# Attention with second key tiles for three of four heads, and the mask addition split between GpSimd and VectorE

**Trace summary.** How to read it: one execution, slowest core, us unless ns; L and a number is a source line. 1 busy time by engine, 2 the same in 40 slices (tenths; PEclk the granted TensorE clock), 3 DMA queues, 4 the chain that set the end, 5 groups by cost and what they waited for, 6 DMA issues and landing times. The chain is left out here.

```text
span 4636.3 us, 102094 instructions
## 1 busy us (share of the span) xinstructions
PE 4245.8 (92%) x36474; PEld 3347.5 (72%) x36474; DVE 2772.4 (60%) x5394; ACT 2199.3 (47%) x3131; POOL 2648.4 (57%) x1000
## 2 busy tenths in 40 slices
PE   3687997999999999998989989778999999999998
PEld 1344885878878787886878778666787788877886
DVE  5554334878878787886868868563444443334433
ACT  3322114878878787886868868521111111111111
POOL 2043005999989999998989989570000016116412
PEclk9587998999999999999999999889999999999999
DMA  6345558899898989989898898571100012002100
GB/s 241 133 163 181 213 208 299 310 305 331 307 322 310 328 313 312 331 305 290 315 293 315 303 301 315 195 241 49 55 27 27 36 54 93 28 34 86 63 33 28
DMA packets 336579, 937.98 MB, mean 202 GB/s; under 512 B 43410, under 2 KB 141714, under 8 KB 266836
## 3 DMA queue, kind: packets, MB, share of 16 engines
q1 hardware_dynamic: 326884, 904.50, 57.0%
q0 software_dynamic: 9584, 32.25, 2.2%
HBM read 808.70 MB, written 127.93 MB: 202 GB/s over the span
## 5 line engine op out<-in xcount | busy, mean ns | idle before, releaser
L896 POOL TENSOR_TENSOR unit<-unit,mask 128x2048 f32<-128x2048 f32 x512 | 2085.3, 4125 | 423.8 <-DMA unit<-in_bias 365.2
L1045 DVE CUSTOM_DVE_ANT_0 unit<-score_ps,unit 128x1024 f32<-128x1024 f32 x1024 | 1213.3, 1223 | 466.5 <-PE score_ps L917 403.8
L988 ACT ACTIVATE unit<-unit,neg_max 128x2048 f32<-128x2048 f32 x512 | 1028.0, 2008 | 18.7 <-DVE neg_max L1052 18.7
L932 PE MATMUL turn_ps<-eye,unit 128*128 128x128 f32 x8192 | 1021.3, 279 | 1.2 <-ACT probs_t L995 0.9
L932 PEld LDWEIGHTS turn_ps<-eye,unit 128*128 128x128 f32 x8192 | 925.6, 143 | 108.9 <-issue 49.0
L995 ACT COPY probs_t<-turn_ps 128x512 f32<-128x512 f32 x1280 | 720.8, 585 | 343.8 <-PE turn_ps L932 343.8
L1532 PE MATMUL ff_fp<-ff_ht,w 128*128 128x512 f32 x3072 | 764.7, 397 | 26.3 <-DVE ff_ht L1639 16.9
L1544 PE MATMUL ff_acc<-w,ff_hid 128*128 128x512 f32 x3072 | 758.5, 396 | 0.0
L917 PE MATMUL score_ps<-k_stack,q_stack 128*128 128x512 f32 x2048 | 631.7, 431 | 119.6 <-DMA k_stack<-k_dram 101.6
L1532 PEld LDWEIGHTS ff_fp<-ff_ht,w 128*128 128x128 f32 x3072 | 574.5, 188 | 170.1 <-DVE ff_ht L1639 17.2
L1544 PEld LDWEIGHTS ff_acc<-w,ff_hid 128*128 128x128 f32 x3072 | 576.9, 188 | 140.4 <-issue 0.3
(11 more groups left out here) (200 smaller groups left out, 3111.4 us busy)
## 6 DMA issues: line engine op xcount, KB each, us to landing
unit<-in_bias SPq DMA_DIRECT2D x512, 1024.0 KB, 7.2
mask<-mask_dram SPq DMA_DIRECT2D x128, 512.0 KB, 4.9
q_stack<-q_dram SPq DMA_DIRECT2D x512, 64.0 KB, 3.1
k_stack<-k_dram SPq DMA_DIRECT2D x128, 256.0 KB, 14.6
mask_dram<-mask_bf SPq DMA_DIRECT2D x32, 512.0 KB, 3.6
x2t<-x2t_dram SPq DMA_DIRECT2D x16, 1024.0 KB, 7.6
q_dram<-qk_parts SPq DMA_DIRECT2D x32, 512.0 KB, 2.8
k_dram<-qk_parts SPq DMA_DIRECT2D x32, 512.0 KB, 2.7
```

Of the source, the lines that this page charges most:

```text
L896: nc.gpsimd.tensor_tensor(unit[u][:], unit[u][:], mask[r % 2][:], ALU.add).then_inc(unit_masked, 1)
L932: last = nc.tensor.transpose(at[:, kk * P:(kk + 1) * P], src[:, keys], keep.eye[:])
L988: nc.scalar.activation(unit[u][:], unit[u][:], ACT.Exp, bias=neg_max[:, u:u + 1], accum_out=total[:, t, h:h + 1]).then_inc(exp_done, 1)
L1045: nc.vector.tensor_tensor_reduce(out=unit[u][:, cols], in0=score_ps[half][:], in1=unit[u][:, cols], scale=1.0, scalar=LOWEST, op0=ALU.add, ...
```

**Timings so far.**

| what | value |
|---|---|
| time, median of 3 runs (lowest to highest) | 4633.51 us (4616.57 to 4638.69) |
| the profiled execution's own time, and its span | 4637.98 us, 4636.3 us |
| TensorE busy, share of the span | 4245.8 us, 92% |
| GpSimd busy | 2648.4 us, 57% |
| VectorE busy | 2772.4 us, 60% |
| ScalarE busy | 2199.3 us, 47% |
| mean granted clock of TensorE | 0.951 |
| bytes moved | 937.98 MB, mean 202 GB/s |

**Computes.**

```python
q = (x @ Wq + bq).reshape(B, S, N_HEAD, HEAD_DIM).transpose(0, 2, 1, 3)
k = (x @ Wk + bk).reshape(B, S, N_HEAD, HEAD_DIM).transpose(0, 2, 1, 3)
v = (x @ Wv + bv).reshape(B, S, N_HEAD, HEAD_DIM).transpose(0, 2, 1, 3)
scores = jnp.einsum('bhqd,bhkd->bhqk', q / math.sqrt(HEAD_DIM), k)
scores = scores + attention_bias                  # (2, 16, 2048, 2048) float32
scores = jnp.where(src_mask, -jnp.inf, scores.astype(jnp.float32))
probs = jax.nn.softmax(scores, axis=-1).astype(v.dtype)
ctx = jnp.einsum('bhqk,bhkd->bhqd', probs, v)
```

**Patch.** The heads 0 to 2 get a second key tile, and groups use the two in turn; the next group's keys for them are requested at the blocks 4, 7 and 10 of a group. Head 3 keeps one tile, requested in the last block after its scores. GpSimd adds the mask to columns 0 to 1791, and VectorE, ahead of its additions of the scores, to the last 256 columns. TensorE's one loop over pairs of blocks becomes a loop over pairs of groups with loops over pairs of blocks in it, and SyncE's loop goes over pairs of groups.

```diff
+    POOLED = 7 * 256
+    AHEAD = 3
+    K_AT = (4, 7, 10)
-        kst = [sb(f"k_stack{h}", [P, S], F32R) for h in range(HG)]
+        kst = [[sb(f"k_stack{h}_{par}", [P, S], F32R) if par == 0 or h < AHEAD else None for h in range(HG)] for par in range(2)]
+        kst[1][AHEAD:] = kst[0][AHEAD:]
...
-                def group(g, first, last):
+                def group(g, par, first, last):
                     for r in range(NB):
                         s = g * NB + r
...
+                        if r in K_AT and not last:
+                            load_k(sp, g + 1, K_AT.index(r), 1 - par)
                         for h in range(HG):
+                            if r == NB - 1 and h == 1 and not last:
+                                for late in range(AHEAD, HG):
+                                    sp.wait_ge(score_ready, (s * HG + late + 1) * 2)
+                                    load_k(sp, g + 1, late, 1 - par)
...
                                 sp.wait_ge(unit_masked, s * HG + HG)
+                                sp.wait_ge(tail_masked, s * HG + HG)
                                 load_mask(sp, to_g, to_r, r % 2)
-                            if not last:
-                                ahead = (r - (NB - 1)) * HG + h
-                                if -3 <= ahead < 1:
-                                    sp.wait_ge(score_ready, ((g * NB + NB - 1) * HG + ahead + 3 + 1) * 2)
-                                    load_k(sp, g + 1, ahead + 3)
...
-                group(0, True, False)
-                with sp.Fori(1, B * NHG - 1) as g:
-                    group(g, False, False)
-                group(B * NHG - 1, False, True)
+                group(0, 0, True, False)
+                with sp.Fori(0, B * NHG // 2 - 1) as pair:
+                    group(pair * 2 + 1, 1, False, False)
+                    group(pair * 2 + 2, 0, False, False)
+                group(B * NHG - 1, 1, False, True)
...
-                    nc.gpsimd.tensor_tensor(unit[u][:], unit[u][:], mask[r % 2][:], ALU.add).then_inc(unit_masked, 1)
+                    nc.gpsimd.tensor_tensor(unit[u][:, 0:POOLED], unit[u][:, 0:POOLED], mask[r % 2][:, 0:POOLED], ALU.add).then_inc(unit_masked, 1)
...
-                            last = mm(at, qst[t][:, h, :], kst[h][:, cols], start=True, stop=True)
+                            last = mm(at, qst[t][:, h, :], kst[par][h][:, cols], start=True, stop=True)
...
+                def pairs(g, par, first):
+                    with pe.Fori(first, NB // 2) as it:
+                        for j in range(NU):
+                            slot(it * 2 + g * NB, g, par, j, False, False)
                 for j in range(NU):
-                    slot(0, j, True, False)
-                with pe.Fori(1, BLOCKS // 2) as it:
-                    for j in range(NU):
-                        slot(it * 2, j, False, False)
+                    slot(0, 0, 0, j, True, False)
+                pairs(0, 0, 1)
+                pairs(1, 1, 0)
+                with pe.Fori(1, B * NHG // 2) as gp:
+                    for par in range(2):
+                        pairs(gp * 2 + par, par, 0)
...
+                def mask_tail(s, t, h):
+                    u = t * HG + h
+                    dve.wait_ge(bias_loaded[u], (s // 2) * 16 + 16)
+                    if h == 0:
+                        dve.wait_ge(m_loaded[t], (s // 2) * 16 + 16)
+                    nc.vector.tensor_tensor(unit[u][:, POOLED:], unit[u][:, POOLED:], mask[t][:, POOLED:], ALU.add).then_inc(tail_masked, 1)
...
                     if half == 0:
                         dve.wait_ge(unit_masked, n + 1)
+                    else:
+                        dve.wait_ge(tail_masked, n + 1)
...
                     if not end:
+                        mask_tail(s0 + j // HG, (j // HG) % 2, j % HG)
                         for half in range(2):
                             add(s0 + j // HG, (j // HG) % 2, j % HG, half)
```

More of the change, by code:

```diff
@@ L803, in attend @@
         v_loaded = [k.sem(f"at_v_loaded{c}") for c in range(4)]
-        unit_masked, score_ready = k.sem("at_unit_masked"), k.sem("at_score_ready")
+        unit_masked, tail_masked, score_ready = k.sem("at_unit_masked"), k.sem("at_tail_masked"), k.sem("at_score_ready")
         added = [k.sem(f"at_added{n}") for n in range(2)]
@@ L826, in load_bias, with load_k @@
             sp.dma_start(unit[u][:], bias_rows[ds((g * HG + h) * S + r * P, P), :]).then_inc(bias_loaded[u], 16)
-        def load_k(sp, g, h):
+        def load_k(sp, g, h, par):
             for a in range(4):
-                sp.dma_start(kst[h][a * DH:(a + 1) * DH, :].bitcast(F32),
+                sp.dma_start(kst[par][h][a * DH:(a + 1) * DH, :].bitcast(F32),
                              scr.k[a % 2, ds((g % NHG) * P + h * DH, DH), ds((g // NHG) * S, S)]).then_inc(k_loaded[h], 16)
@@ L874, in _ @@
                         if r == 0:
-                            load_k(sp, 0, h)
+                            load_k(sp, 0, h, 0)
                         load_bias(sp, 0, r, h)
@@ L905, in _, with scores @@
                 mm = nc.tensor.matmul
-                def scores(s, t, h):
+                def scores(s, g, par, t, h):
                     n = s * HG + h
@@ L910, in scores @@
                         pe.wait_ge(q_loaded[t], (s // 2) * 64 + 64)
-                    pe.wait_ge(k_loaded[h], (s // NB) * 64 + 64)
+                    pe.wait_ge(k_loaded[h], g * 64 + 64)
                     for half in range(2):
@@ L953, in weigh, with slot @@
                     last.then_inc(pv_quarter, 1)
-                def slot(s0, j, begin, end):
+                def slot(s0, g, par, j, begin, end):
                     if not end:
-                        scores(s0 + j // HG, (j // HG) % 2, j % HG)
+                        scores(s0 + j // HG, g, par, (j // HG) % 2, j % HG)
                     m = j - LAG - HG
@@ L967, in slot @@
                         weigh(s0 + m // HG, (m // HG) % 2, m % HG)
+                def pairs(g, par, first):
+                    with pe.Fori(first, NB // 2) as it:
+                        for j in range(NU):
+                            slot(it * 2 + g * NB, g, par, j, False, False)
                 for j in range(NU):
-                    slot(0, j, True, False)
-                with pe.Fori(1, BLOCKS // 2) as it:
-                    for j in range(NU):
-                        slot(it * 2, j, False, False)
+                    slot(0, 0, 0, j, True, False)
[4 more added lines that the diff above has]
+                        pairs(gp * 2 + par, par, 0)
                 for j in range(PV_LAG):
-                    slot(BLOCKS, j, False, True)
+                    slot(BLOCKS, B * NHG, 0, j, False, True)
             @block.scalar
```

**Outcome.** New time over old: 1.0785, so slower.

| what | before | after |
|---|---|---|
| time, median | 4636.1 us (4 runs, 4616.57 to 4644.16) | 4996.02 us (4 runs, 4977.22 to 5018.57) |
| ratio, 95% interval | | 1.0785 (1.0729 to 1.0841) |
| span of the profiled execution | 4636.3 us | 4992.3 us |
| VectorE busy in the whole span | 2772.4 us | 3531.7 us |
| GpSimd busy | 2648.4 us | 2440.0 us |

The account below looks back on a forecast made before the run. TensorE was taken to pace the attention stage at 16.14 us per block, GpSimd close behind. Seven group ends at 14 us give 98 us, less 18 leaves 80 saved from 4636.1: 4555 us, range 4515 to 4615.

Parts of the forecast that it names:

- 98 us saved at the seven group ends: TensorE's key waits and lost clock at group ends: about 14 us each, 98 us that second tiles for three heads can remove.
- took 18 us off: Deduction from the 98 us for denser DMA traffic before group ends and leftovers at the fourth head, leaving 80.
- VectorE's added work: Attention stage: 256 more columns add 1.2 us per block, taking VectorE from 13.9 to 15.1 us of TensorE's 16.14.
- the price of VectorE's 256 columns: Each 256-column mask addition on VectorE costs about 0.31 us, by its 1024-column addition of 1223 ns.
- the relief of GpSimd: Attention stage: GpSimd's mask additions fall to 7/8, from 16.5 to 14.4 us per block, and no longer limit.
- The other side named: TensorE's register sums or VectorE's late additions stretch 512 units by 0.3 us, 154 us, giving 4690 us; chance of slower 0.08.

**Why the prediction was wrong.**

The prediction was 4555 us, faster by 1.7%; the kernel took 4996.02 us. The prediction counted 98 us saved at the seven group ends, where TensorE waits for keys, and took 18 us off. It held that VectorE's added work fits beside TensorE's 16.14 us per block (128 queries, four heads), and that GpSimd, relieved of 1/8 of its columns, no longer limits.

**The main cause: VectorE's new addition waits for GpSimd's.** The step that failed is the price of VectorE's 256 columns: 0.31 us, scaled from the 1024-column addition of 1223 ns, hence 1.2 us per block and 15.1 us of VectorE's work in a block. The addition measured 1643 ns, 6.6 us per block. The row it was scaled from is not the same kind of instruction: that addition takes the scores from PSUM and the bias from SBUF, while the new one takes both operands from SBUF, beside a GpSimd that adds in SBUF for 20.00 of every 20 us between the group ends of the kernel before. Such an addition took 405 ns where no GpSimd instruction was in its way and up to 3877 where one of 3.6 us had just begun; 370 of the 512 began well within a GpSimd addition, and each of these ended 0.28 to 0.29 us after it. With an instruction in its place that takes a maximum over the same 256 columns and so reads one SBUF tile, the mask of these columns left out, that instruction took 410 ns and the kernel 4550.1 us. With GpSimd's addition cut in two halves the longest wait halved and the kernel took 4656.58 us (one run). With the split of the mask addition put alone into the kernel before it took 5055.61 us (one run), and with the key part alone 4555.52 us: the loss is all in the split.

The Trainium skill has this rule in "SBUF — State Buffer", section "Who interferes with whom": a VectorE instruction with two SBUF inputs contends with a GpSimd instruction that reads SBUF, because its second input comes through a read interface that the two engines share, and what they share is "an exclusive lock". The runs agree: 3.08 us instead of 0.41 for the addition that started 0.8 us into a GpSimd instruction of 3.61 us.

**From the wait to the time.** VectorE's other work in the stage is 1752.49 us by the windows of the kernel before, 13.7 us per block. With 6.6 us that is 20.3 us, a little too much, since successive instructions overlap by some 0.08 us in the trace: by the windows of the kernel after, VectorE is busy for 2508.68 us, 19.6 us per block. The stage takes 2541.8 us, 19.9 us per block (20.17 in the blocks shown), so VectorE now sets the pace. The additions cost 841.4 us in all where 512 of 0.41 us would be 210. Of those 631 us VectorE's former idle time took up part; the stage got 341 us longer. That TensorE waits for VectorE, and GpSimd for masks (545.1 us), are results of this and no causes. The masks come late because SyncE issues them in order behind loads that wait for TensorE: from 1300 to 2900 us it waited 835.7 us for transposes and 221.0 us for scores, and 0.8 us for VectorE's additions.

**Right: the key part.** The prediction put TensorE's losses at the group ends at 98 us and took 18 off for a denser use of the DMA queues and for leftovers at the fourth head, a gain of 80. With the key part alone the time went from 4629.27 to 4555.52 us, 74 us. That the 80 came so near is in part luck. In the profiled runs the attention stage, from the first to the last transposed unit, got shorter by the whole 98 us (2101.7 against 2200.3 us). The rest of the program behind it got 17 us longer (1705.5 against 1688.8 us), for which the prediction had no term. That part is also long in the whole change (1708.2 us) and not with the split alone (1691.7 us), so it goes with the key tiles, requests and loops. In it TensorE is idle for 13.1 us in four stretches before products of the last stage, for which the profile names no releaser and which the kernel before doesn't have; their cause is open. After the change the key waits are 21.9 us, two of them, and with the key part alone (29.8 us of key waits) TensorE is busy for at least 39.77 us of every 40 from 1300 to 1620 us of the span, longer than a group; before, a group's end brought windows of 14.45 and 15.22 us of 20.

**Of little worth: the relief of GpSimd.** The prediction held that GpSimd, with 16.5 us per block, would limit once the stalls are gone. With the key part alone it was indeed busy for all of 40 us, and VectorE waited 130.6 us for it. But TensorE is so close behind that the run in which GpSimd did 7/8 of the columns, and VectorE took a maximum in place of its addition and never waited, was only 5 us faster (4550.1 against 4555.52 us, intervals overlapping). Even without its waits, the split had next to nothing to win here.

**The other side named was the right place with the wrong mechanism.** The prediction named VectorE's late additions, or register sums in TensorE's loops, at 0.3 us per unit and 4690 us. With the loops but without the split the kernel was 74 us faster; a cost of theirs shows nowhere, unless the 17 us behind the attention stage are one. The split cost 440.5 us against the kernel with the key part alone, 0.86 us per unit over 512 units, nearly three times the 0.3 us; and what VectorE did was not to come late but to wait for GpSimd within an instruction.

**It could have been read in the trace of before.** Its last stage has VectorE instructions with the same operation and kinds of operands as the new one: a subtraction of two SBUF tiles. It takes 0.69 us in the median and 4.995 at most, and the 26 of 256 that start well within a GpSimd instruction end 0.54 to 0.55 us after that. The same operation with one source in PSUM, the scaling of the output in the attention stage, takes 0.258 to 0.292 us, though 105 of its 128 instances start within a GpSimd addition. So the price hangs on where the operands lie and not on the operation. The rows of the kernel before (durations in ns: min/median/max):

```profile
L1650 DVE TENSOR_TENSOR ff_hid<-ff_sig,ff_hid x256: 691/693/4995, 3163.0 to 4608.2; 128x512 fp32r<-128x512 f32 x128
L1070 DVE TENSOR_TENSOR ctx_out<-out_ps,inv_t x128: 258/260/292, 789.0 to 2953.3; 128x128 f32<-128x128 f32 x128
```

A cast from SBUF to SBUF waits too. In the same stage VectorE's cast to the high parts takes 0.43 us; where GpSimd's 2048-column addition runs it takes 3.87 us, and ends 0.28 us after it. The timeline of the kernel before, both engines:

```profile
3352.35 4.60 POOL L1463 TENSOR_TENSOR ff_res<-ff_res,ff_gate_out 128x2048 f32<-128x2048 f32 x1 [84.97 <-DMA ff_res<-x_dram]
3353.36 3.87 DVE L1648 CAST ff_hid<-ff_sig 128x512 fp32r<-128x512 f32 x1 [1.40 <-PE ff_acc L1544]
...
3358.96 0.43 DVE L1648 CAST ff_hid<-ff_sig 128x512 fp32r<-128x512 f32 x1 [0.34 <-PE ff_acc L1544]
```

GpSimd's addition ends at 3356.95 and the cast at 3357.23. In the attention stage of the kernel before VectorE had no such instruction of any size: the scores come from PSUM, and so do the transposed tiles that it copies and the outputs that it scales.

**What to carry to other kernels.**

Price an instruction that moves to VectorE by a row with the same kinds of operands, not by its column count: with two SBUF sources beside a busy GpSimd, 256 columns cost what was left of GpSimd's instruction and 0.3 us more, in place of 0.4 us. Before work is split between these two engines, look at the spread from the shortest to the longest of VectorE's instructions with sources in SBUF; a spread as long as one GpSimd instruction points to this wait, which is shown as busy time. Two parts of a change that help different bounds are best timed apart: here one gained 74 us, and the other cost 440 us and hid it.

**What the runs showed of the hardware that was not expected.**

- The wait counts as busy time of the waiting engine and has no releaser in the profile: VectorE shows 20.00 of 20 us while it waits for most of L1055's 1643 ns.
- A stream of GpSimd instructions back to back does not shut VectorE out: each of the 370 additions that had to wait finished 0.28 to 0.29 us after the end of the one GpSimd instruction that it met, and GpSimd's next instruction is then 0.2 us longer (3.80 against 3.61 us in the median).
- Having one SBUF source does not settle it: the maximum over 256 columns never waited (389 to 420 ns), and neither did the addition of scores from PSUM (1210 to 1226 ns), but the cast from SBUF to SBUF did (3.87 us instead of 0.43). What sets these apart wasn't tried; "SBUF — State Buffer" of the Trainium skill, section "Who interferes with whom", says that copies and casts can enter a mode that uses both of VectorE's port pairs and that a reduction can't, which agrees with these durations.
